# Counting of a graph kernel's second sort inside the sum of neighbours, its placing inside the first moments

**Profile.** The page is one execution under the profiler, slowest core; times in us unless marked ns, Lnnn a source line. Parts: engine busy times, 40 slices in busy tenths (PEclk is TensorE's granted clock), DMA queues, the critical chain, the costliest instruction groups (busy, mean ns, idle before and its releaser), DMA issues. The chain is left out here.

```text
span 5976.1 us, 95103 instructions
## 1 busy us (share of the span) xinstructions
PE 3735.4 (63%) x17445; PEld 2398.2 (40%) x17457; DVE 4080.9 (68%) x15964; ACT 3157.9 (53%) x9373; POOL 2931.4 (49%) x2841
## 2 busy tenths in 40 slices
PE   8888501999996865899983357776610003447764
PEld 5535301999992543344432135554300001113432
DVE  7699723999997983222227757777858887757863
ACT  7726401555551653455447755555546665548853
POOL 0026575666661650222220046665777773457567
PEclk9999855999998995899995579998865555569987
DMA  7700011111100008433338878886622223332122
GB/s 260 261 1 1 11 50 40 31 31 30 31 28 4 1 4 280 132 92 91 90 103 290 290 251 281 279 280 209 183 85 76 77 76 109 112 118 67 46 82 68
DMA packets 487168, 679.63 MB, mean 114 GB/s; under 512 B 126008, under 2 KB 260842, under 8 KB 486996
## 3 DMA queue, kind: packets, MB, share of 16 engines
q1 hardware_dynamic: 394452, 529.96, 27.5%
q0 software_dynamic: 92544, 147.98, 9.4%
HBM read 363.70 MB, written 329.33 MB: 116 GB/s over the span
## 5 line engine op out<-in xcount | busy, mean ns | idle before, releaser
L1305 POOL DMA_INDIRECT edge_from_rows<-normed_stream,edge_twice x200 | 211.1, 1056 | 501.7 <-DVE edge_twice L1576 387.4
L1274 ACT ACTIVATE mlp_g<-mlp_psG,mlp_b 128x512 f32<-128x512 f32 x392 | 269.3, 687 | 333.4 <-PE mlp_psG L1250 333.0
L1289 DVE SCALAR_TENSOR_TENSOR mlp_u<-mlp_psU,mlp_b,mlp_t 128x512 f32<-128x512 f32 x98 | 73.6, 751 | 532.8 <-PE mlp_psU L1256 532.8
L1305 POOL DMA_INDIRECT mlp_attr_rows<-in_edge_attr,dst_edge x200 | 199.1, 996 | 469.4 <-DMA attr_sorted<-mlp_attr_rows 429.7
L936 POOL DMA_INDIRECT attend_hs<-normed,attend_gidx x200 | 285.4, 1427 | 218.8 <-ACT attend_gidx L1018 182.3
L1084 PE MATMUL attend_psM<-ident,attend_prod 128*128 128x128 f32 x3200 | 390.1, 275 | 0.8 <-DVE attend_prod L1006 0.8
L1084 PEld LDWEIGHTS attend_psM<-ident,attend_prod 128*128 128x128 f32 x3200 | 382.8, 192 | 3.7 <-DVE attend_prod L1006 1.4
L2397 PE MATMUL fold_psF<-dst_through,ones 128*128 128x1 f32 x2 | 0.6, 347 | 584.8 <-PEq L141 584.8
L1250 PE MATMUL mlp_psG<-mlp_t,mlp_w 128*128 128x512 f32 x784 | 355.5, 596 | 14.3 <-ACT mlp_t L1268 14.3
L1256 PE MATMUL mlp_psU<-mlp_g,mlp_w 128*128 128x512 f32 x784 | 352.3, 592 | 0.0
L1312 POOL DMA_INDIRECT out<-fold_y,dst_last x200 | 198.4, 992 | 219.3 <-ACT fold_y L2365 168.6
(11 more groups left out here) (575 smaller groups left out, 13396.9 us busy)
## 6 DMA issues: line engine op xcount, KB each, us to landing
normed_stream<-norm_xh SPq DMA_DIRECT2D x98, 512.0 KB, 2.9
edge_xh<-normed_stream SPq DMA_DIRECT2D x196, 256.0 KB, 5.7
norm_xin<-in_x SPq DMA_DIRECT2D x194, 256.0 KB, 3.3
own_rows<-edge_rows SPq DMA_DIRECT2D x50, 512.0 KB
update_xh<-own_rows SPq DMA_DIRECT2D x50, 512.0 KB, 3.9
normed<-norm_h SPq DMA_DIRECT2D x98, 256.0 KB, 3.1
attended<-norm_y SPq DMA_DIRECT2D x98, 256.0 KB, 2.9
moments_y<-attended SPq DMA_DIRECT2D x98, 256.0 KB, 4.0
```

The costliest lines, as they stand in the source:

```text
L1274: nc.scalar.activation(g[:, u % 2, m, :], psG[m][:], ACT.Gelu, bias=b1[:, m:m + 1]).then_inc(G_sb, 1)
L1305: pool.indirect_dma_start(out=dst, out_offset=None, in_=table, in_offset=bass.IndirectOffsetOnAxis(ap=idx, axis=0), bounds_check=bound, oo ...
```

**Starting point.**

- median of three executions: 5966.61 us
- profiled execution, own time: 5977.85 us
- span in its profile: 5976.1 us
- busy: PE, DVE, ACT, POOL: 3735.4, 4080.9, 3157.9, 2931.4 us
- TensorE clock, mean: 0.809
- DMA: 679.63 MB, mean 114 GB/s
- source sort's scatters: 196, busy 190.4 us, idle before them 216.8 us
- target sort's scatters: 196, busy 190.2 us, idle before them 216.1 us
- gathers of the sum of neighbours: 200, busy 199.3 us, idle before them 78.4 us

**Task.**

```python
N, E, EMB, HID, H = 50000, 25000, 128, 512, 8
A, B = src, dst                                   # edge_index
q, k, v = (linear(x).reshape(N, H, 16) for linear in (wq, wk, wv))
score = einsum('ehd,egd->ehg', q[A], k[B])
ssum = segment_sum(score, A, N)
cnt = segment_sum(ones(E), A, N)
score = softmax(ssum / maximum(cnt, 1))
out = einsum('ehg,egd->ehd', score, v).reshape(N, EMB) @ wo + bo
x = batchnorm(out + x, g1, be1)                   # needs the moments of all nodes
h = gelu(x @ w1 + b1) @ w2 + b2
x = batchnorm(h + x, g2, be2)
# the later layers gather x[src] and sum over dst
```

**Change tried.** The sort is split into two classes: `KeyCounts` (load, split the keys, count, starts of the keys) and `KeyPlaces` (places and scatters). Each can run as a stage or inside another one; `SortState` holds in SBUF what goes from one to the other. The source sort keeps both, as two stages. The target sort's counting runs in the sum of neighbours, and its placing in the first moments, which now come ahead of the target's plan. The placing itself is rewritten in both: a step takes a pair of tiles; the keys of a tile reach all partitions by a DMA from DRAM instead of ScalarE's diagonal and TensorE's product with ones; the records are scattered from where they lie, without VectorE's copy; one addition gives the places of two tiles; the places have a column for each tile, so they are never written twice. The sum of neighbours takes its indices from the plan without ScalarE's copy and has four buffers of rows instead of two. The moments transpose into two PSUM buffers instead of four.

```diff
+class KeyPlaces:
...
+    def sp_keys(self, sp, c, u):
+        if isinstance(c, int) and c == self.pairs - 1:
+            return
+        after(sp, self.ranked, 4 * (c - R + 1))
+        with self.nc.allow_non_contiguous_dma("keys to all partitions"):
+            sp.dma_start(self.keys[:, u, :], self.key[bass.ds(c * (2 * P), 2 * P)].rearrange("(a e) -> a e", a=1)
+                         .broadcast_to([P, 2 * P])).then_inc(self.got[u], 16)
+    def pool_clear(self, pool):
+        pool.memset(self.last_keys[:], self.s.N).then_inc(self.blank, 1)
+    def pool_send(self, pool):
+        bound = pool.to_reg(self.s.EP - 1)
+        for t in range(self.s.tiles):
+            if t % 2 == 0:
+                pool.wait_ge(self.placed, t // 2 + 1)
+                pool.sem_inc(self.step, 1)
+            scatter_rows(pool, self.rec, self.hold.recs[:, t, :], self.place[:, t:t + 1], bound, self.sent)
+        pool.wait_ge(self.sent, 16 * self.s.tiles)
+    def dve_hot(self, dve, c, u):
+        for q in range(2):
+            t, w = c * 2 + q, u % 2 * 2 + q
+            after(dve, self.updated, t - R + 2)
+            one_hots(self.nc, self.hold, self.hot_hi[:, w, :], self.hot_lo[:, w, :], t).then_inc(self.hot, 1)
+    def dve_look(self, dve, c, u):
+        nc = self.nc
+        if isinstance(c, int) and c == self.pairs - 1:
+            dve.wait_ge(self.last_got, 16)
+        else:
+            landed(dve, self.got, c, u)
+        after(dve, self.placed, c - 1)
+        for q in range(2):
+            t, w = c * 2 + q, u % 2 * 2 + q
+            nc.vector.scalar_tensor_tensor(self.junk2[:, q, :], self.keys_of(c, u, q), self.hold.key[:, bass.ds(t, 1)], self.k.lower[:],
+                                           ALU.is_equal, ALU.mult, accum_out=self.rank[:, u % 2, q:q + 1]).then_inc(self.ranked, 1)
+            dve.wait_ge(self.looked, t + 1)
+            nc.vector.scalar_tensor_tensor(self.junk[:, q, :], self.look[q][:], 1.0, self.hot_lo[:, w, :],
+                                           ALU.mult, ALU.mult, accum_out=self.base[:, u % 2, q:q + 1]).then_inc(self.ranked, 1)
+    def dve_place(self, dve, c, u):
+        dve.wait_ge(self.ranked, 4 * c + 4)
+        self.nc.vector.tensor_tensor(self.place[:, bass.ds(c * 2, 2)], self.rank[:, u % 2, :], self.base[:, u % 2, :],
+                                     ALU.add).then_inc(self.placed, 1)
+    def pe_seed(self, pe):
+        self.nc.tensor.matmul(self.count[:], self.k.ident[:], self.hold.starts[:], start=True, stop=False,
+                              skip_group_check=True).then_inc(self.updated, 1)
+    def pe_update(self, pe, c, u, q):
+        nc, t, w = self.nc, c * 2 + q, u % 2 * 2 + q
+        pe.wait_ge(self.hot, t + 1)
+        after(pe, self.hotT_sb, t - 1)
+        nc.tensor.transpose(self.psH[q][:], self.hot_hi[:, w, :], self.k.ident16[:]).then_inc(self.hotT_ps, 1)
+        pe.wait_ge(self.copied, t + 1)
+        nc.tensor.matmul(self.count[:], self.hot_hi[:, w, :], self.hot_lo[:, w, :], start=False, stop=False,
+                         skip_group_check=True).then_inc(self.updated, 1)
+    def pe_look(self, pe, c, u, q):
+        t, w = c * 2 + q, u % 2 * 2 + q
+        pe.wait_ge(self.hotT_sb, t + 1)
+        after(pe, self.ranked, t * 2 - 2)
+        self.nc.tensor.matmul(self.look[q][:], self.hotT[:, w, :], self.table[:, w, :], start=True, stop=True).then_inc(self.looked, 1)
+    def act_copies(self, act, c, u, q):
+        nc, t, w = self.nc, c * 2 + q, u % 2 * 2 + q
+        act.wait_ge(self.updated, t + 1)
+        after(act, self.looked, t - R + 1)
+        nc.scalar.copy(self.table[:, w, :], self.count[:]).then_inc(self.copied, 1)
+        act.wait_ge(self.hotT_ps, t + 1)
+        nc.scalar.copy(self.hotT[:, w, :], self.psH[q][:]).then_inc(self.hotT_sb, 1)
...
 def sum_neighbours(...):
...
-        got_rows = st.sb("rows", [P, 2, J, D])
-        idx = st.sb("idx", [P, 2, J], U32)
+        got_rows = st.sb("rows", [P, R, J, D])
...
+                counts.pool_clear(pool)
                 bound = pool.to_reg(s.NP - 1)
-                def gather(c, u):
-                    pool.wait_ge(idx_ready, c + 1)
-                    after(pool, chain, (c - 1) * J)
-                    pool.sem_inc(tick, 1)
+                for c in range(n):
+                    after(pool, add_chain, (c - R + 1) * J)
+                    pool.sem_inc(step, 1)
                     for q in range(J):
-                        pool.indirect_dma_start(out=got_rows[:, u, q, :], out_offset=None, in_=H,
-                                                in_offset=bass.IndirectOffsetOnAxis(ap=idx[:, u, q:q + 1], axis=0),
-                                                bounds_check=bound, oob_is_err=False).then_inc(got[u], 16)
-                each(pool, n, gather)
-            @block.scalar
-            def _(act):
-                def index(c, u):
-                    sent(act, got, c, u, J)
-                    nc.scalar.copy(idx[:, u, :], plan.other[:, bass.ds(c * J, J)]).then_inc(idx_ready, 1)
-                each(act, n, index)
+                        gather_rows(pool, got_rows[:, c % R, q, :], H, plan.other[:, c * J + q:c * J + q + 1], bound, got[c % R])
...
+                def hot(c, u):
+                    for q in range(R):
+                        counts.dve_hot(dve, c * R + q, q)
+                each_pair(dve, [(0, hot, quads), (0, add, n)])
...
+                counts.pe_turn(pe)
+                each(pe, s.tiles, lambda t, u: counts.pe_count(pe, t, u), R)
+                counts.pe_starts(pe)
+                pe.wait_ge(add_chain, n * J)
...
 def node_moments(...):
...
-        psT = [st.ps(f"psT{i}", [P, CH]) for i in range(R)]
+        psT = [st.ps(f"psT{i}", [P, CH]) for i in range(2)]
...
+                places.sp_last_keys(sp)
                 def load(c, u):
                     after(sp, T_ps, c - R + 1)
...
                 def store(c, u):
                     sp.wait_ge(T_sb, c + 1)
                     sp.dma_start(U[bass.ds(c * P, P), :], turned[:, u, :]).then_inc(us[u], 16)
-                each_phases(sp, n, [load, None, None, store], R)
+                each_phases(sp, n, [(0, lambda c, u: places.sp_keys(sp, c, u)), (0, load), (4, store)], R)
                 all_landed(sp, us, n)
+            @block.gpsimd
+            def _(pool):
+                places.pool_clear(pool)
+                places.pool_send(pool)
             @block.tensor
             def _(pe):
-                def turn(c, u):
-                    landed(pe, yl, c, u)
-                    after(pe, T_sb, c - R + 1)
-                    after(pe, stat, c - R + 1)
-                    for j in range(J):
-                        last = nc.tensor.transpose(psT[u][:, j * P:(j + 1) * P], y[:, u, j, :], k.ident[:])
-                    last.then_inc(T_ps, 1)
-                each(pe, n, turn, R)
+                def turn(c, u, half):
+                    if half == 0:
+                        landed(pe, yl, c, u)
+                        after(pe, T_sb, c - 1)
+                    for j in range(half * J // 2, (half + 1) * J // 2):
+                        last = nc.tensor.transpose(psT[u % 2][:, j * P:(j + 1) * P], y[:, u, j, :], k.ident[:])
+                    if half:
+                        last.then_inc(T_ps, 1)
+                places.pe_seed(pe)
+                each_phases(pe, n, [(0, lambda c, u: places.pe_update(pe, c, u, 0)), (1, lambda c, u: places.pe_look(pe, c, u, 1)),
+                                    (0, lambda c, u: turn(c, u, 0)), (0, lambda c, u: places.pe_update(pe, c, u, 1)),
+                                    (0, lambda c, u: places.pe_look(pe, c, u, 0)), (0, lambda c, u: turn(c, u, 1))], R)
             @block.scalar
             def _(act):
                 def take(c, u):
                     act.wait_ge(stat, c + 1)
                     sent(act, us, c, u)
-                    nc.scalar.copy(turned[:, u, :], psT[u][:]).then_inc(T_sb, 1)
-                each(act, n, take, R)
+                    nc.scalar.copy(turned[:, u, :], psT[u % 2][:]).then_inc(T_sb, 1)
+                each_phases(act, n, [(0, lambda c, u: places.act_copies(act, c, u, 0)), (2, take),
+                                     (0, lambda c, u: places.act_copies(act, c, u, 1))], R)
...
-                each(dve, n, measure, R)
+                each_phases(dve, n, [(2, lambda c, u: places.dve_place(dve, c, u)), (0, lambda c, u: places.dve_hot(dve, c, u)),
+                                     (1, measure), (1, lambda c, u: places.dve_look(dve, c, u))], R)
...
 def program(nc, a, t):
...
+        turning = stack.enter_context(ExitStack())
+        dst_sort = SortState(turning, nc, s, "dst_sort")
         with ExitStack() as inner:
             src_plan = Plan(inner, nc, s, "src")
-            sort_edges(nc, k, s, a["src"], a["dst"], a["edge_weight"], t["rec_src"])
+            with ExitStack() as sorting:
+                src_sort = SortState(sorting, nc, s, "src_sort")
```

(173 more changed lines are left out.)

169 lines of the change are left out of this document (118 added, 51 removed).

**Predicted.** GpSimd's gathers were to pace the sum, VectorE and GpSimd's scatters the placing; merged moments had VectorE at 2.5 plus 0.7 us a chunk, TensorE 3.1. -415 + 5 - 38 + 155 = -293 gave 5674 us, range 5600 to 5770.

**After the run.** Change in run time: -4.7%.

The changed kernel takes 5686.21 us (median of four executions, 5677.78 to 5695.86) against 5966.77 us beside it: a ratio of 0.953, 95% interval 0.9515 to 0.9544, 281 us less. The profiled execution has a span of 5675.7 us and a mean TensorE clock of 0.816.

What follows compares the result with a forecast made beforehand.

Steps and rivals of the forecast that it cites:

- The target sort leaves the chain: Second sort, a stage of its own after attention: deleting that stage was to take 415 us off the kernel.
- The sum of neighbours barely grows: Sum of neighbours with the second sort's counting inside: still paced by GpSimd's gathers at 1.30 us each, +5 us.
- The source sort's placing: First sort's 196 tiles: from 1.53 to 1.30 us a tile, held by VectorE and GpSimd's scatters, saving 45 us.
- one more stage: First sort, split into counting and placing: the added stage was to cost 7 us, leaving -38 us.
- The merged moments: First moments with the second sort's placing inside: 3.4 us a chunk, 98 chunks, 333 us plus 10 of ends, +155 us.
- the danger named: Merged moments: TensorE's waits keep its clock at 0.50, 6.5 us a chunk, kernel about 6020 us; slower given 0.03.
- TensorE's relief: Placing: TensorE loses the key matmul of 275 ns a tile.

**Why the prediction held, and the one term that was off.**

The main cause of the 281 us is that the second sort's work moved into stages which another resource paced: its counting into the sum of neighbours, paced by GpSimd's gathers, and its placing into the first moments, paced by DMA. With the new form of the sorts alone, both sorts standing by themselves, the kernel took 5904.1 us, 65 us less than 5968.9. With the counting put inside the sum of neighbours as well it took 5809.8 us (94 less), with the placing inside the first moments instead 5777.8 us (126 less), and with both 5686.2 us (218 less). The last three savings are counted from the 5904.1 us. The two mergings are additive and make up 218 of 281 us.

Step by step:

- The target sort leaves the chain: forecast 415 us, it was 418.1 in the trace.
- The sum of neighbours barely grows: forecast +5 us, measured +5.3 with the plan ahead of it, of which 2.9 lie between the first and the last gather. GpSimd's gathers pace it at 1.32 us each, against 1.31 with the counting taken out again. VectorE's load rose from 13.7 to 31.1 us in 50 and stayed below GpSimd's 38.5. The counting's loads and splitting ran beside the first gathers: its first one-hot starts 12 us after the first gather.
- The source sort's placing was expected to fall from 1.53 to 1.30 us a tile, 45 us, with 7 us lost to one more stage. This is the term that was mis-sized, and the step of the forecast that failed: a tile takes 1.39 us, so the loop gave 31.6 us (300.6 to 269.0). The additional stage cost nothing that shows, since the whole sort is 33.3 us shorter. The forecast was 38, so the two slips partly cancel, and that is luck. The forecast let the time of a tile fall about as the number of VectorE's instructions (7.8 to 6.5), which is 0.18 us for each one removed. The rows below show that the removed ones held VectorE for 0.07 us each, and that most of the gain came from another place.
- The merged moments: forecast 3.4 us a chunk, measured 3.36; forecast +155 us for the stage, measured +160. That VectorE would hold it (two tiles and a statistics) is shown: with the statistics cut from 512 to 128 columns, 0.40 us less on VectorE, the step took 3.00 us and the kernel 34 us less by the ratios, 27 by the medians. TensorE, for which the forecast had 3.1 us a step, was busy for 2.7.
- TensorE's clock was the danger named: at 0.50 the forecast had the stage at 637 us. The old moments ran at 0.50 with TensorE 59% busy; the merged ones at 1.00 with it 80% busy. The Trainium skill ("TensorE: Matmul & The Clock Gate", section "What's actually happening") has the throttled clock as the default state, released by activity. By that rule the busier merged stage is the likelier one to run at the higher level, and the trace agrees: 1.00 from 1800 to 2100 us.
- Taking the keys' product off TensorE, which the forecast counted as TensorE's relief, had no effect. With the product and ScalarE's diagonals put back in both placings, the kernel took 5682.7 us, the same; in the merged moments VectorE still had 831 instructions in 200 us, where it has 828. The forecast let VectorE set the pace, so this did not move its sum.

The sum came to -293 us; the touched stages measure -286 in the two traces, and the medians -281. The two profiled executions lie 300 us apart because code that the change leaves alone took 14.5 us less in the one of the changed kernel; single executions of that kernel spread over 18 us, so such differences are not put down to the change.

What a tile costs VectorE in the placing is read from the distances of starts. In the kernel before, one tile, with start, duration and tiles:

```profile
560.26 0.16 DVE L385 TENSOR_TENSOR sort_in_src_place<-sort_in_src_rank,sort_in_src_base 128x1 uint32<-128x1 f32 x1
560.33 0.25 DVE L386 COPY sort_in_src_outrec<-sort_in_src_recs 128x4 f32 x1
560.40 0.25 DVE L350 TENSOR_SCALAR sort_in_src_hot_hi<-sort_in_src_iota_h,sort_in_src_lanes 128x128 bf16<-128x128 f16 x1
560.57 0.32 DVE L351 TENSOR_SCALAR sort_in_src_hot_lo<-sort_in_src_iota_h,sort_in_src_lanes 128x392 bf16<-128x392 f16 x1
561.00 0.35 DVE L376 SCALAR_TENSOR_TENSOR sort_in_src_junk<-sort_in_src_psT,sort_in_src_lanes,lower 128x128 f32<-128x128 f32 x1
```

In the changed kernel, from the end of one pair into the next; the first row writes out the sum that the instruction ahead of it has formed:

```profile
562.82 0.08 DVE L412 DVE_READ_ACCUMULATOR place_in_src_junk<-place_in_src_look,place_in_src_hot_lo 128x1 f32 x1
563.04 0.16 DVE L417 TENSOR_TENSOR place_in_src_place<-place_in_src_rank,place_in_src_base 128x2 f32 x1
563.28 0.25 DVE L337 TENSOR_SCALAR place_in_src_hot_hi<-src_sort_iota,src_sort_high 128x128 bf16<-128x128 f16 x1
563.45 0.32 DVE L338 TENSOR_SCALAR place_in_src_hot_lo<-src_sort_iota,src_sort_low 128x392 bf16<-128x392 f16 x1
563.68 0.25 DVE L337 TENSOR_SCALAR place_in_src_hot_hi<-src_sort_iota,src_sort_high 128x128 bf16<-128x128 f16 x1
563.84 0.32 DVE L338 TENSOR_SCALAR place_in_src_hot_lo<-src_sort_iota,src_sort_low 128x392 bf16<-128x392 f16 x1
564.07 0.35 DVE L409 SCALAR_TENSOR_TENSOR place_in_src_junk<-place_in_src_keys,src_sort_key,lower 128x128 f32<-128x128 int32 x1
```

Means over 420 to 650 us of both traces say the same. Before, the addition and the copy each held VectorE for 0.07 us, though they lasted 0.15 and 0.25 us. The instruction behind the low one-hot started 0.49 us after that one's start, and VectorE had stood idle for 0.12 us of it; the profile puts the longer of these waits down to TensorE's product of the keys. Now the instruction behind a low one-hot starts 0.24 us after it, which saves 0.25 us a tile. This holds with the keys' product put back too, so it does not need the DMA. Against it stands the addition of places. It was put one tile late and started at once; now it takes the pair whose accumulators have only just been read, starts 0.13 us after the last of these reads has ended, and the next one-hot starts 0.26 us after the addition. From the start of that last accumulator read to the one-hot this is 0.47 us a pair, 0.24 us a tile, where addition and copy together took 0.15. The balance is 0.25 - 0.09 = 0.16 us a tile, which is the fall that was measured (1.54 to 1.39). An addition put one pair later was not tried. GpSimd leaves little room there: its two scatters of a pair start 1.31 us apart, so by an estimate a pair of them needs 2.6 of the 2.77 us.

The overlap of short VectorE instructions is what makes an instruction's duration a bad price. A stretch of VectorE in the merged moments, with start, duration and tiles:

```profile
1904.02 0.25 DVE L337 TENSOR_SCALAR moments_hot_hi<-dst_sort_iota,dst_sort_high 128x128 bf16<-128x128 f16 x1
1904.18 0.32 DVE L338 TENSOR_SCALAR moments_hot_lo<-dst_sort_iota,dst_sort_low 128x392 bf16<-128x392 f16 x1
1904.41 0.25 DVE L337 TENSOR_SCALAR moments_hot_hi<-dst_sort_iota,dst_sort_high 128x128 bf16<-128x128 f16 x1
1904.58 0.31 DVE L338 TENSOR_SCALAR moments_hot_lo<-dst_sort_iota,dst_sort_low 128x392 bf16<-128x392 f16 x1
1904.81 0.69 DVE L1255 BATCH_NORM_STATS2 moments_stats<-moments_psT 128x512 f32 x1
1905.42 0.33 DVE L409 SCALAR_TENSOR_TENSOR moments_junk<-moments_keys,dst_sort_key,lower 128x128 f32<-128x128 int32 x1
```

The one-hots last 0.25 and 0.32 us but start 0.16 and 0.23 us apart, so a pair costs 0.40 us and not 0.57. The Trainium skill ("VectorE: DVE Perf Modes", section "The DRAIN you can't avoid") says that an instruction waits for the pipeline of the one before to empty, but that one which is not held starts earlier; the trace shows the second case all through these lines.

**What to carry to other kernels.**

Before moving a piece of work, write down for both stages which resource paces them and at what share. Here a loop that VectorE paced fitted beside one that DMA paced, and the merged step cost little more than the sum of what the busiest engine did in both: VectorE's 2 x 1.27 us for the tiles and 0.6 us for the statistics, 3.1 us, in a step of 3.36. Relieving an engine that does not pace, as the keys' DMA did for TensorE and ScalarE, bought nothing and loaded another resource. Price an instruction by the distance of starts, not by its duration and not by a share of the instruction count, and look at what the instruction behind it waits for.

**What the runs showed that was not expected.**

Spreading the keys by DMA loads the DMA engines more than its bytes would suggest. It moves 131,072 bytes for a pair of tiles, 48 GB/s in the source sort's placing. There the DMA share is 0.19 to 0.22, where it was 0.02 without these transfers. The moments alone move 290 GB/s at 0.88, so for the same bytes the keys take about a quarter more time of the DMA engines. In the target sort's placing, when it stood alone with the counting merged, the same transfers at 46 to 51 GB/s took a share of 0.29 to 0.36, at least half as much again; why the two placings differ is open. In the merged moments the keys took the share from 0.60 to 0.79, and with the statistics cut to 128 columns the share stood at 0.97.
